# The first q cosine term on VectorE, and the causal mask of all eight items on TensorE

### What is the reference?

```
qkv = x @ c_attn_w.T + c_attn_b
q_lat = q @ q2l_w.T + q2l_b;  k_lat, v_lat = (k, v) @ kv2l_w.T + kv2l_b
q_lat = q_lat * cos + _rotate_half(q_lat) * sin          # k_lat alike
q_for_k = q_lat @ wqk_w.T + wqk_b
att = einsum('bhql,bhkl->bhqk', q_for_k, k_lat) * L ** (-0.5)
att = softmax(where(causal, att, -inf))
y_lat = einsum('bhqk,bhkl->bhql', att, v_lat)
y = (y_lat @ l2o_w.T + l2o_b) ... @ cproj_w.T + cproj_b
x = x + y;  x = x + ffn(layernorm(x))                    # three layers of signs
```

### What was edited?

Item 3 had its mask applied by GpSimd, and item 4 by VectorE; both now take TensorE's way, as the other six items do. The cosine term of the first q half goes from ScalarE and GpSimd to VectorE.

```diff
-MASK_ON_POOL = (3, 4)
-MASK_ON_DVE = (4,)
+MASK_ON_POOL = ()
+MASK_ON_DVE = ()
...
-FIRST_ON_POOL = (('q', 0, 0),)
+FIRST_ON_POOL = ()
```

### What did one profiled run look like?

One profiled execution on the slowest core, in us unless ns is written; L12 is line 12 of the kernel. 1 busy time (PEld: TensorE's weight loads), 2 busy tenths in 40 slices (PEclk: granted clock), 3 DMA queues, 4 the chain that ended last, 5 costly groups with the idle time before them and its releaser, 6 DMA issues.

```text
span 123.1 us, 3108 instructions; the slowest of 8 cores (121.3 to 123.1 us)
## 1 busy us (share of the span) xinstructions
PE 109.7 (89%) x1168; PEld 69.8 (57%) x1168; DVE 92.0 (75%) x222; ACT 68.8 (56%) x148; POOL 49.2 (40%) x58
## 2 busy tenths in 40 slices
PE   5999768685979699999999999999999999888990
PEld 4785444532226464557555656666655686676880
DVE  1686598896899979999699859997873534367751
ACT  1222316711624599966597847746677988525340
POOL 2341743400799868998940000198000094010000
PEclk9999999998599999999999999999999999999998
DMA  3889422538795515134233000000000000000101
GB/s 91 175 224 262 152 88 77 168 80 191 147 239 196 185 63 171 45 128 148 81 105 106 1 0 5 3 1 5 0 1 6 1 3 5 0 5 0 43 0 43
DMA packets 8976, 9.98 MB, mean 81 GB/s; under 512 B 1057, under 2 KB 7521, under 8 KB 8961
## 3 DMA queue, kind: packets, MB, share of 16 engines
q1 hardware_dynamic: 7754, 8.97, 25.9%
q10 hardware_dynamic: 1208, 0.82, 2.3%
HBM read 3.61 MB, written 0.26 MB: 31 GB/s over the span
## 4 chain that ended last, share of the span: by engine, by line
PE 79%; DVE 8%; ACT 6%; issue 4%; POOL 1%; DVEq 0%; POOLq 0%
PE bank L984 14%; PE bank L964 14%; PE bank L914 9%; PE bank L1060 6%; PE bank L772 4%; DVE partial L1385 4%; PE bank L855 4%; PE bank L961 3%; PE bank L927 3%; PE bank L789 3%; PE bank L924 3%; PE bank L903 2%; PE bank L992 2%; PE bank L1090 1%; PE bank L942 1%
## 5 line engine op out<-in xcount | busy, mean ns | idle before, releaser
L1385 DVE TENSOR_REDUCE partial<-bank 128x1 f32<-128x512 f32 (+2 forms) x72 | 44.7, 683 | 5.4 <-PE bank L914 4.5
L1211 ACT ACTIVATE probs<-bank 128x512 f32<-128x512 f32 (+2 forms) x80 | 40.2, 564 | 13.1 <-PE bank L964 12.6
L964 PE MATMUL bank<-qs_all,ks_all 97*128 97x256 f16 (+3 forms) x192 | 26.5, 246 | 0.0
L914 PE MATMUL bank<-ks_all,qs_all 96*128 96x256 f16 (+1 forms) x64 | 18.0, 341 | 2.1 <-issue 1.2
L984 PE MATMUL bank<-probs,vg 128*9 128x256 f32 (+3 forms) x384 | 19.0, 327 | 0.0
L964 PEld LDWEIGHTS bank<-qs_all,ks_all 97*128 97x128 f16 x192 | 15.0, 97 | 6.3 <-issue 1.7
L984 PEld LDWEIGHTS bank<-probs,vg 128*9 128x9 f32 x384 | 8.1, 90 | 8.5 <-issue 3.0
L716 POOL TENSOR_TENSOR rope<-rope 128x512 f32<-128x512 f32 x9 | 11.4, 1268 | 2.9 <-DVE rope L1319 1.9
L914 PEld LDWEIGHTS bank<-ks_all,qs_all 96*128 96x128 f16 x64 | 5.7, 98 | 7.1 <-issue 1.8
L732 POOL TENSOR_SCALAR probs<-probs 128x256 f32<-128x256 f32 x4 | 3.4, 845 | 15.2 <-ACT probs L1211 15.2
L666 POOL TENSOR_TENSOR rstd<-rstd,power 128x2 f32<-128x2 f32 x6 | 4.2, 705 | 12.9 <-DVE rstd L1264 12.8
(11 more groups left out here) (132 smaller groups left out, 179.7 us busy)
## 6 DMA issues: line engine op xcount, KB each, us to landing
ks_all<-klat_hi SPq DMA_DIRECT2D x14, 128.0 KB, 2.3
in_parts<-qk_parts SPq DMA_DIRECT2D x6, 192.0 KB, 4.1
cos_sin<-in_cos_sin SPq DMA_DIRECT2D x2, 512.0 KB, 6.4
ks_all<-klat_lo SPq DMA_DIRECT2D x8, 128.0 KB, 2.3
qs_all<-qlat_hi SPq DMA_DIRECT2D x6, 128.0 KB, 2.4
pack_bits<-in_bits SPq DMA_DIRECT2D x1, 448.0 KB, 5.4
x_keys<-in_x_keys SPq DMA_DIRECT2D x3, 128.0 KB, 3.9
qs_all<-qlat_lo SPq DMA_DIRECT2D x3, 128.0 KB, 2.3
```

The source lines that it names most:

```text
L914: last = nc.tensor.matmul(job[:, h * w:(h + 1) * w], qs[g][0:PARTS, h0 + h, i * P:(i + 1) * P], ks[g][0:PARTS, h0 + h, k0:k0 + w], start=T ...
L964: last = nc.tensor.matmul(to[:, h, :], ks[g][0:SHIFT_ROW + 1, e * heads + h, j * P:(j + 1) * P], qs[g][0:SHIFT_ROW + 1, e * heads + h, q0: ...
L1211: nc.scalar.activation(probs[unit % RING][:, e * heads:(e + 1) * heads, 0:n], bank[S_BANKS[m % len(S_BANKS)]][:, 0:heads * n].rearrange("p ...
L1385: nc.vector.tensor_reduce(partial[:, g, h0:h0 + heads, half, slot:slot + 1].rearrange("p h o -> p (h o)"), job[:, 0:heads * w].rearrange(" ...
```

### What were the times without the change?

| | before |
|---|---|
| median of 3 runs | 124.91 us (124.57 to 125.17) |
| profiled execution | 125.18 us, span of its slowest core 123.1 us |
| spans of the 8 cores | 121.3 to 123.1 us |
| TensorE busy | 109.7 us (89%), 1168 matmuls |
| VectorE busy | 92.0 us (75%) |
| ScalarE busy | 68.8 us (56%) |
| GpSimd busy | 49.2 us (40%) |
| chain that ended last | PE 79%, DVE 8%, ACT 6%, issue 4% |

### What did the forecast say?

It took the early part to be bound by VectorE waiting on GpSimd and the late part by a full TensorE; -1.0 + 0.96 - 0.25, about -0.3 us, gave 124.6 us, range 123.6 to 125.7.

### What happened to the run time?

About level: a run takes 0.42% less time than it did.

| | before | after |
|---|---|---|
| median of 10 runs each | 125.06 us (124.57 to 125.39) | 124.43 us (124.19 to 126.25) |
| ratio of the two | | 0.9958, 95% interval 0.9941 to 0.9975 |
| profiled execution, span of its slowest core | 125.18 us, 123.1 us | 124.39 us, 122.3 us |
| spans of the 8 cores | 121.3 to 123.1 us | 120.3 to 122.3 us |

A forecast was written before the change was run, and what follows sets the result against it.

The forecast's parts named there:

- within 0.5%: Whole kernel: time within 0.5% of before, chance 0.39, against 0.36 for faster and 0.25 for slower by over 0.5%.
- The prologue: Before the first q turn: VectorE no longer waits 1.45 us for GpSimd's cosine half; 0.9 to 1.1 us off.
- That the lead is carried on: Projection, first scores and gather: a chain behind the early steps, so the 0.9 to 1.1 us should move with it.
- The strongest counter-case: Behind the first scores: the early gain ends in the transfer wait, TensorE still pays 0.96 us; 125.8 us, no separate chance.
- Item 3's masks: Late, on TensorE busy 10.00 of 10.00 us: its half of 0.96 us paid in full, GpSimd's mask work having been hidden.
- Item 4's masks: Late: the other half of TensorE's 0.96 us, less 0.2 to 0.3 us from VectorE's masks ahead of the products.
- The sum: Whole kernel: -1.0 early, +0.96 for twelve mask matmuls, -0.25 back from VectorE's masks; about -0.3 us.

### Why was the prediction right, and which term was too small?

**The main cause.** The kernel gains 0.42% (124.43 against 125.06 us) because the q cosine term on VectorE makes the prologue 1.29 us shorter up to the first turn of q, and the mask matmuls of items 3 and 4 on TensorE take 0.56 us of it back. With the cosine moved alone, the kernel ran at 0.9897 of before (0.9866 to 0.9928), and its stretch from the end of item 2 to the last operation was as long as before, 46.29 against 46.28 us. With the masks moved alone it ran at 1.0015 of before (0.998 to 1.005) in one timing and at 1.0084 (1.0046 to 1.0121) in another, and the same stretch was 46.84 us. In the mean span of the cores that kept their clock, the cosine alone was worth 1.2 and 1.05 us in its two timings, and the masks alone cost 0.6 and 0.7 us. The forecast was 124.6 us, 0.3 us faster, with "within 0.5%" as the likeliest class at 0.39. Direction and mechanism held; the ratio lies within 0.5%, but its interval (0.9941 to 0.9975) reaches past that limit, so the class was a near thing.

**The prologue: right mechanism, term too small.** The prediction took 0.9 to 1.1 us off: VectorE's q add would no longer wait 1.45 us for GpSimd's cosine product, and the turn of q on TensorE would come as soon as the k matmuls end, even if the add still took 1.36 us. Measured are 1.29 us. The add took 0.52 us and was done well before TensorE was free, so that only TensorE's own k matmuls stood ahead of the turn, which began 0.16 us before the end that their row gives; with an add of 1.36 us, and 0.15 us from its end to the turn as in the kernel before (16.83 to 16.98 us), the turn would have come 0.96 us sooner and not 1.29. The reason for the 1.36 us was that the add ran beside GpSimd: in the kernel before the add started at 15.47 us, 0.07 us after GpSimd's subtraction, which ended at 16.55, and the add ended only at 16.83. Holding that subtraction back until the add was done, with nothing else changed, cut the add to 0.43 us and the time to 0.9921 of before (0.9882 to 0.996). The turn then came 0.94 us sooner: of the 1.29 us, some 0.9 us can be had without moving the cosine at all. The Trainium skill says so on "SBUF — State Buffer", section "Who interferes with whom": a VectorE instruction with two SBUF inputs contends with a GpSimd instruction that reads SBUF, and whichever issues first holds the shared port while the other blocks. The trace agrees in both orders: GpSimd's own add for k took 1.78 us where VectorE's k add of 0.69 us had started 0.04 us ahead of it, and its next add for k, of the same size, took 1.27 us.

**That the lead is carried on: right.** The strongest counter-case, the lead ending in a wait for transfers behind the first scores, did not come: the cosine alone was 1.3 us faster at the end. On the way the lead changes a little. At the last group of scores for the first maxima (L927) it is 1.44 us on the cores' median, 10.53 us after the first k add instead of 11.97. About 0.2 us is given back later: from the first scores that are exponentiated (L964) to the end of item 2 every core of a kernel with the cosine moved takes about 33.38 us where the others took about 33.18. One wait of TensorE for a ScalarE copy (L1128, 0.18 us) is seen there on every core where the cosine was moved and on no other, not even with the subtraction held back, where the turn also came sooner; why the copy comes late was not tried.

**Item 3's masks: right.** The prediction charged this half in full, 4 x 0.06 + 2 x 0.12 = 0.48 us, since TensorE was busy 10.00 of 10.00 us and GpSimd's work was hidden. The item grew from 12.80 to 13.27 us, and putting only its masks back on GpSimd took 0.45 us off the stretch from item 2 to the end. GpSimd's 4 masks, about 1.5 us each, had cost nothing there.

**Item 4's masks: right direction, too dear.** Charged were 0.48 us less 0.2 to 0.3. Measured are 0.11 us in the median: 0.17 us on four cores and 0.03 on the other four. VectorE's masks did stand ahead of the products: the 24 product matmuls behind them went from 1.05 us to 0.84 us once they were gone. The same stretch in the timeline of the kernel before (one of the four cores with 0.17), from the last scores for the maxima over the products to the next mask matmul, and then in that of the kernel after:

```profile
88.59 0.39 PE L935 MATMUL bank<-ks_all,qs_all 96*64 96x128 f16 x8
...
94.26 1.05 PE L984 MATMUL bank<-probs,vg 128*9 128x192 f32 x24
...
95.25 0.23 PE L961 MATMUL bank<-pack_masks 128*128 128x128 bf16 x1
```

```profile
87.66 0.39 PE L935 MATMUL bank<-ks_all,qs_all 96*64 96x128 f16 x8
...
93.70 0.84 PE L984 MATMUL bank<-probs,vg 128*9 128x192 f32 x24
...
94.47 0.23 PE L961 MATMUL bank<-pack_masks 128*128 128x128 bf16 x1
```

The products begin 5.67 us after L935 before and 6.04 after: the six mask matmuls cost 0.37 us up to there, where 0.48 were charged. The next mask matmul begins 6.66 us after L935 before and 6.81 after, so the shorter products give 0.2 us back, as the prediction said, and 0.15 us are left. Why it is still less on the other four cores was not looked into.

**The sum.** Forecast -1.0 + 0.96 - 0.25 = -0.3 us; by the traces -1.29 + 0.2 + 0.56 = -0.5 us (-0.7 with the lead of 1.44 us at L927), and the timed ratio gives -0.5 us. The gain in the prologue was put 0.3 us too low and the cost of the masks 0.15 us too high, both to the careful side; the 0.2 us that is given back on the way was no term of the sum, and that it cancels a part of the two is luck.

### What carries over to other kernels?

When a two-part change is nearly neutral, cost the parts apart: here the half that moved the cosine was worth 1.3 us, and the half that moved the masks should have been left out. A helper engine's work is free only while the main engine has nothing to wait for and shares nothing with it: GpSimd's masks late in the kernel cost nothing, its cosine product and its subtraction in the prologue cost 1.3 us together. If an elementwise operation on VectorE takes three times as long in one place as in another, look at what GpSimd does at that moment before moving work; one wait that changes their order may be enough.

### What did the runs show of the hardware?

An add of 256 columns with both inputs in SBUF took 0.42 to 0.43 us where no GpSimd operation ran beside it and 1.36 us when GpSimd's subtraction of 1.15 us began 0.07 us earlier; it ended 0.28 us after GpSimd did. In the kernel after it began at 15.32 us, during GpSimd's add for k (13.78 to 15.56 us), took 0.52 us and again ended 0.28 us after it. So the gain of the change owes something to how little of GpSimd's operation was left. The profile counts this time as busy time of VectorE (1.36 us of one add), not as a wait.

TensorE's clock also differed between the prologues. In the second profiled execution of the kernel with the masks moved alone, three cores had a granted clock of half speed (1.2 GHz against 2.4) from about 18 to 22 us, after TensorE had waited for the turn of q. Timeline and windows view of core 2 (stretch, length, busy us of PE, PEld, DVE, ACT and POOL, granted clock, DMA share, GB/s):

```profile
18.13 0.67 PE L900 MATMUL bank<-rope,pack_turn 128*128 128x256 f32 x2 [2.56 <-DVE rope L1344]
...
16.00:18.00 2.00, 0.00 (x0) 0.00 (x0) 1.37 (x2) 0.00 (x0) 1.71 (x2) 1.00 0.39 131
18.00:20.00 2.00, 1.87 (x7) 1.61 (x8) 1.95 (x4) 0.47 (x1) 0.55 (x1) 0.77 0.19 66
20.00:22.00 2.00, 2.00 (x4) 0.91 (x3) 1.70 (x4) 0.78 (x2) 0.72 (x1) 0.50 0.38 102
```

On those three cores the last group of scores for the first maxima (L927) began 13.0 us after the first k add, on the five others 11.97 us: a drop costs 1.0 us. TensorE's idle time before the turn was 2.56, 1.89 and 2.49 us on the three cores, and 1.12 or 1.13 us on four of the five that kept their clock; the fifth waited 1.95 us, and in other executions one core of the kernel before waited 1.86 us and one with the masks moved 1.58, and none of them fell. So a long wait stands ahead of each early drop, but does not always bring one. With the cosine moved this wait is gone, and no such early drop was seen. Drops as such are not bound to the old prologue: one core of the kernel before and one of the full change with item 3's mask on GpSimd had one at 28 to 34 us, in the stretch of the first maxima.

Over all executions under 130 us, 22 of 58 had a core with a mean clock of 0.986 or less where the q cosine comes from GpSimd (the kernel before and the masks alone), and 4 of 32 where it comes from VectorE; with the subtraction held back it was 2 of 9. So a part of the timed gain may be that fewer cores fall, beside the shorter chain; no run isolates the two. These drops also go far to explain why the masks alone timed so differently: 1 of 10 executions had one in the first timing, beside 9 of 21 of the kernel before, and 7 of 9 in the second, beside 5 of 18. Why they were so frequent in that second timing stays open.
